# Relative attention: later half's transfers in two parts, unused cells set once, probability scratch in turns

## The edit

For t = 1, each of the four transfers is made in two parts. The first part holds rows 0 to 63 and leaves out 64 of their 256 columns; the second holds rows 64 to 127 whole. The left-out cells of the two odd score tiles are set to the large negative number and those of the odd probability tile to zero, once, by GpSimd at the start of the stage; the left-out cells of the probability scratch are zeroed among the fills of the layer norm ahead. The probability scratch has room for two sequences, used in turns, where it had room for all eight. The counts that semaphores wait for follow the number of parts.

```diff
@@ -1102,35 +1102,54 @@
 
 
 class RelativeScratch:
+
+
     def __init__(self, core):
         nc = core.nc
         self.core = core
         self.PITCH = [2 * P, S + P]
         self.W = [P, S]
         self.Z = [P, P - 1]
+        self.TRIM = P // 2
         self.scores = [nc.dram_tensor(f"rel_scores{t}", (2, QB, HB, P * self.PITCH[t]), F32).ap() for t in range(TB)]
-        self.probs = [nc.dram_tensor(f"rel_probs{t}", (B, H, self.Z[t] + P * self.W[t]), F32).ap() for t in range(TB)]
-
-    def view(self, of, offset, pitch, cols, heads=HB):
-        return bass.AP(tensor=of.tensor, offset=of.offset + offset, ap=[[pitch, P], [of.shape[-1], heads], [1, cols]])
+        self.probs = [nc.dram_tensor(f"rel_probs{t}", (2, H, self.Z[t] + P * self.W[t]), F32).ap() for t in range(TB)]
+
+    def parts(self, t):
+        if t == 0:
+            return [(slice(0, P), 0)]
+        return [(slice(0, P // 2), self.TRIM), (slice(P // 2, P), 0)]
+
+    def view(self, of, offset, pitch, rows, cols, heads=HB):
+        return bass.AP(tensor=of.tensor, offset=of.offset + offset + rows.start * pitch,
+                       ap=[[pitch, rows.stop - rows.start], [of.shape[-1], heads], [1, cols]])
 
     def scores_write(self, n, blk, t):
-        return self.view(self.scores[t][n % 2, blk], 0, self.PITCH[t], self.W[t])
+        return [(rows, slice(cut, self.W[t]), self.view(self.scores[t][n % 2, blk], cut, self.PITCH[t], rows, self.W[t] - cut))
+                for rows, cut in self.parts(t)]
 
     def scores_read(self, n, blk, t):
-        return self.view(self.scores[t][n % 2, blk], P - 1, self.PITCH[t] - 1, self.W[t])
+        return [(rows, slice(0, self.W[t] - cut),
+                 self.view(self.scores[t][n % 2, blk], P - 1, self.PITCH[t] - 1, rows, self.W[t] - cut))
+                for rows, cut in self.parts(t)]
 
     def probs_write(self, n, blk, t):
-        return self.view(self.probs[t][n, blk * HB:(blk + 1) * HB], self.Z[t], self.W[t], self.W[t])
+        return [(rows, slice(0, self.W[t] - cut),
+                 self.view(self.probs[t][n % 2, blk * HB:(blk + 1) * HB], self.Z[t], self.W[t], rows, self.W[t] - cut))
+                for rows, cut in self.parts(t)]
 
     def probs_read(self, n, blk, t):
-        return self.view(self.probs[t][n, blk * HB:(blk + 1) * HB], 1 - t, self.W[t] + 1, self.W[t])
+        return [(rows, slice(cut, self.W[t]),
+                 self.view(self.probs[t][n % 2, blk * HB:(blk + 1) * HB], 1 - t + cut, self.W[t] + 1, rows, self.W[t] - cut))
+                for rows, cut in self.parts(t)]
 
     def preload(self):
         fill = self.core.fill
-        later = [(self.view(self.scores[t][par, blk], self.W[t], self.PITCH[t], P),
+        whole, first = slice(0, P), slice(0, P // 2)
+        later = [(self.view(self.scores[t][par, blk], self.W[t], self.PITCH[t], whole, P),
                   fill[:, 0:1, :].to_broadcast([P, HB, P])) for par in range(2) for blk in range(QB) for t in range(TB)]
-        return later + [(self.probs[t][:, :, 0:self.Z[t]].rearrange("b h z -> (b h) z"), fill[:, 1, 0:self.Z[t]])
+        later += [(self.view(self.probs[1][par, blk * HB:(blk + 1) * HB], self.Z[1] + S - self.TRIM, S, first, self.TRIM),
+                   fill[0:P // 2, 1:2, 0:self.TRIM].to_broadcast([P // 2, HB, self.TRIM])) for par in range(2) for blk in range(QB)]
+        return later + [(self.probs[t][:, :, 0:self.Z[t]].rearrange("b h z -> (b h) z"), fill[0:2 * H, 1, 0:self.Z[t]])
                         for t in range(TB)]
 
 
...
@@ -1197,6 +1216,11 @@
         def exists(u):
             return 0 <= u < NU
 
+        def parts(u):
+            return len(scratch.parts(place(u)[2]))
+
+        PARTS = [sum(parts(v) for v in range(u)) for u in range(NU + 1)]
+
         def by_head(tile, u):
             return tile[:, 0:size(u)].rearrange("p (h s) -> p h s", h=2 * NJ)
...
@@ -1215,25 +1239,35 @@
                     wait_rel_moved(sp, u)
                     if u >= 2 * QB * TB:
                         old = u - 2 * QB * TB
-                        sp.wait_ge(dist_in[old % SLOTS].sem, dist_in[old % SLOTS].at(16 * (old // SLOTS + 1)))
-                    sp.dma_start(scratch.scores_write(*place(u)), by_head(dist[:, u % DIST_SLOTS], u)).then_inc(dist_out.sem, 16)
+                        sp.wait_ge(dist_in[old % SLOTS].sem, dist_in[old % SLOTS].at(16 * parts(old) * (old // SLOTS + 1)))
+                    for rows, cols, to in scratch.scores_write(*place(u)):
+                        sp.dma_start(to, by_head(dist[:, u % DIST_SLOTS], u)[rows, :, cols]).then_inc(dist_out.sem, 16)
 
                 def read_dist(u):
-                    sp.wait_ge(dist_out.sem, dist_out.at(16 * (u + 1)))
+                    sp.wait_ge(dist_out.sem, dist_out.at(16 * PARTS[u + 1]))
                     if u >= SLOTS:
                         sp.wait_ge(exped.sem, exped.at(u - SLOTS + 1))
-                    sp.dma_start(by_head(s_sb[:, u % SLOTS], u), scratch.scores_read(*place(u))).then_inc(dist_in[u % SLOTS].sem, 16)
+                    if u == 1:
+                        sp.wait_ge(edges.sem, edges.at(2))
+                    for rows, cols, of in scratch.scores_read(*place(u)):
+                        sp.dma_start(by_head(s_sb[:, u % SLOTS], u)[rows, :, cols], of).then_inc(dist_in[u % SLOTS].sem, 16)
 
                 def write_probs(u):
                     sp.wait_ge(exped.sem, exped.at(u + 1))
-                    sp.dma_start(scratch.probs_write(*place(u)), by_head(p_sb[:, u % P_SLOTS], u)).then_inc(probs_out.sem, 16)
+                    if u >= 2 * QB * TB:
+                        old = u - 2 * QB * TB
+                        done = shifted_in[old % SHIFT_SLOTS]
+                        sp.wait_ge(done.sem, done.at(16 * parts(old) * (old // SHIFT_SLOTS + 1)))
+                    for rows, cols, to in scratch.probs_write(*place(u)):
+                        sp.dma_start(to, by_head(p_sb[:, u % P_SLOTS], u)[rows, :, cols]).then_inc(probs_out.sem, 16)
 
                 def read_probs(u):
-                    sp.wait_ge(probs_out.sem, probs_out.at(16 * (u + 1)))
+                    sp.wait_ge(probs_out.sem, probs_out.at(16 * PARTS[u + 1]))
                     if u >= SHIFT_SLOTS:
                         sp.wait_ge(s_transposed.sem, s_transposed.at(QUADS[u - SHIFT_SLOTS + 1]))
                     done = shifted_in[u % SHIFT_SLOTS]
-                    sp.dma_start(by_head(shifted[:, u % SHIFT_SLOTS], u), scratch.probs_read(*place(u))).then_inc(done.sem, 16)
+                    for rows, cols, of in scratch.probs_read(*place(u)):
+                        sp.dma_start(by_head(shifted[:, u % SHIFT_SLOTS], u)[rows, :, cols], of).then_inc(done.sem, 16)
 
                 for to, of in first_loads:
                     sp.dma_start(to, of).then_inc(first_loaded.sem, 16)
...
@@ -1259,6 +1293,11 @@
                 nc.gpsimd.memset(v_sb[:], 0.0)
                 pool.wait_ge(ones_filled.sem, ones_filled.at(1))
                 nc.gpsimd.memset(ones[:, 1], 0.0).then_inc(constants.sem, 1)
+                first = slice(0, P // 2)
+                for r in range(1, SLOTS, TB):
+                    ins = nc.gpsimd.memset(by_head(s_sb[:, r], 1)[first, :, S - scratch.TRIM:S], NEG)
+                ins.then_inc(edges.sem, 1)
+                nc.gpsimd.memset(by_head(shifted[:, 1], 1)[first, :, 0:scratch.TRIM], 0.0).then_inc(edges.sem, 1)
                 for u in range(NU):
                     pool.wait_ge(topped.sem, topped.at(u + 1))
```

More of the change, by code:

```diff
@@ L1168, in relative_attention @@
         first_loaded, loaded = st.count("first_loaded"), st.count("loaded")
-        ones_filled, constants = st.count("ones_filled"), st.count("constants")
+        ones_filled, constants, edges = st.count("ones_filled"), st.count("constants"), st.count("edges")
         q_done, k_done, v_done = st.count("q_done"), st.count("k_done"), st.count("v_done")
@@ L1252, in _ @@
                 sp.wait_ge(loaded.sem, loaded.at(16 * len(loads)))
-                for done in shifted_in:
-                    sp.wait_ge(done.sem, done.at(16 * NU // SHIFT_SLOTS))
+                for r, done in enumerate(shifted_in):
+                    sp.wait_ge(done.sem, done.at(16 * parts(r) * NU // SHIFT_SLOTS))
             @block.gpsimd
@@ L1330, in shifted_transposes @@
                     done = shifted_in[u % SHIFT_SLOTS]
-                    pe.wait_ge(done.sem, done.at(16 * (u // SHIFT_SLOTS + 1)))
+                    pe.wait_ge(done.sem, done.at(16 * parts(u) * (u // SHIFT_SLOTS + 1)))
                     if quad >= 1:
@@ L1461, in move_dist @@
                     if u >= DIST_SLOTS:
-                        act.wait_ge(dist_out.sem, dist_out.at(16 * (u - DIST_SLOTS + 1)))
+                        act.wait_ge(dist_out.sem, dist_out.at(16 * PARTS[u - DIST_SLOTS + 1]))
                     nc.scalar.copy(dist[:, u % DIST_SLOTS, 0:size(u)].rearrange("p (j a) -> p j a", j=NJ),
@@ L1469, in exponentiate @@
```

(6 more changed lines are left out.)

## The program it belongs to

```python
x = x + _L0_attn_ref(_layernorm(x), w_attn, w_proj, embk, embv)

def _L0_attn_ref(x, w_attn, w_proj, embk, embv):
    ...
    rel = jnp.tril(idx[:, None] - idx[None, :])
    rk = embk[rel]
    rv = embv[rel]
    att = jnp.einsum('bhtd,bhsd->bhts', q, k) * scale + jnp.einsum('bhtd,tsd->bhts', q, rk)
    att = jnp.where(causal[None, None], att, -jnp.inf)
    att = jax.nn.softmax(att, axis=-1)
    y = jnp.einsum('bhts,bhsd->bhtd', att, v) + jnp.einsum('bhts,tsd->bhtd', att, rv)
    y = y.transpose(0, 2, 1, 3).reshape(B, T, C)
    return y @ w_proj
```

## Where the time went without the edit

| what | before |
|---|---|
| median of three runs | 2583.03 us |
| the profiled execution, its own time | 2599.18 us |
| its span in the trace | 2597.3 us |
| TensorE matmul busy over the span | 2256.7 us (87%) |
| mean granted TensorE clock, share of full | 0.912 |
| main DMA queue, share of 16 engines' span | 31.3% |
| the four large transfers of t = 1 | 16 each, 1024 KB, 7.4 to 9.4 us to landing |

### One profiled run, no edit

The page is one execution under the profiler, slowest core; times in us unless marked ns, Lnnn a source line. Parts: engine busy times, 40 slices in busy tenths (PEclk is TensorE's granted clock), DMA queues, the critical chain, the costliest instruction groups (busy, mean ns, idle before and its releaser), DMA issues. The chain is left out here.

```text
span 2597.3 us, 44686 instructions
## 1 busy us (share of the span) xinstructions
PE 2256.7 (87%) x18264; PEld 1658.1 (64%) x18264; DVE 1317.8 (51%) x1685; ACT 1003.5 (39%) x1749; POOL 474.0 (18%) x328
## 2 busy tenths in 40 slices
PE   5899979999888889978987699997899897799994
PEld 3566656667565653333455599996666665699993
DVE  3455537776776862237777422223677586311114
ACT  2566645520444434521165112111565564233331
POOL 1322311020321000001100122221344200122221
PEclk7899999999898879978998699998899998699996
DMA  6999960010000010005100566664000002455542
GB/s 206 318 324 328 330 185 17 1 34 1 26 2 19 1 50 1 1 0 127 38 1 3 231 226 221 217 228 159 10 2 2 18 1 82 179 184 183 183 148 101
DMA packets 209062, 284.79 MB, mean 110 GB/s; under 512 B 18496, under 2 KB 190160, under 8 KB 197216
## 3 DMA queue, kind: packets, MB, share of 16 engines
q1 hardware_dynamic: 201376, 261.48, 31.3%
q0 software_dynamic: 7488, 20.46, 2.3%
HBM read 201.56 MB, written 71.17 MB: 105 GB/s over the span
## 5 line engine op out<-in xcount | busy, mean ns | idle before, releaser
L2415 PE MATMUL psum<-L_ffn_tile_in,L_ffn_first 128*128 128x128 f32 x2964 | 347.5, 277 | 0.0
L2415 PEld LDWEIGHTS psum<-L_ffn_tile_in,L_ffn_first 128*128 128x128 f32 x2964 | 341.2, 194 | 0.1
L2453 PE MATMUL psum<-L_ffn_second,L_ffn_places 128*128 x1092 | 248.8, 379 | 1.2 <-DVE L_ffn_tile_out L2739 0.7
L2453 PEld LDWEIGHTS psum<-L_ffn_second,L_ffn_places 128*128 128x128 f32 x1092 | 201.5, 190 | 26.2 <-issue 2.0
L624 ACT COPY L_xattn_probsT<-psum 77x512 f32<-77x512 f32 x256 | 135.8, 578 | 88.2 <-PE psum L503 88.2
L2557 ACT ACTIVATE L_ffn_places<-psum,L_ffn_first 128x128 f32<-128x128 f32 x312 | 89.2, 369 | 189.5 <-PE psum L2415 189.5
L2377 POOL DMA_INDIRECT L_ffn_out_rows<-L_ffn_tile_out,L_ffn_put_at x78 | 77.0, 987 | 437.3 <-ACT L_ffn_tile_out L2564 224.5
L503 PE MATMUL psum<-identity,L_xattn_probs 128*77 128x128 f32 x1024 | 142.2, 283 | 15.6 <-ACT L_xattn_probsT L624 15.6
L2739 DVE TENSOR_SCALAR L_ffn_tile_out<-psum,L_ffn_slot 128x256 f32<-128x256 f32 x39 | 18.9, 484 | 248.7 <-PE psum L2453 248.7
L503 PEld LDWEIGHTS psum<-identity,L_xattn_probs 128*77 128x77 f32 x1024 | 119.0, 152 | 35.6 <-ACT L_xattn_probs L617 18.5
L1265 POOL TENSOR_TENSOR L_attn_scores<-L_attn_scores,L_attn_max 128x1024 f32<-128x1024 f32 (+1 forms) x32 | 87.8, 2750 | 234.3 <-DVE L_attn_max L1530 234.3
(11 more groups left out here) (439 smaller groups left out, 4493.5 us busy)
## 6 DMA issues: line engine op xcount, KB each, us to landing
L_ffn_first<-in_L_ffn_first SPq DMA_DIRECT2D x39, 1408.0 KB, 6.5
L_ffn_first<-in_L_ffn_first SPq DMA_DIRECT2D x39, 1028.0 KB, 4.9
rel_scores<-L_attn_by_distance SPq DMA_DIRECT2D x16, 1024.0 KB, 9.4
L_attn_scores<-rel_scores SPq DMA_DIRECT2D x16, 1024.0 KB, 7.7
rel_probs<-L_attn_probs SPq DMA_DIRECT2D x16, 1024.0 KB, 8.5
L_attn_probs_by_distance<-rel_probs SPq DMA_DIRECT2D x16, 1024.0 KB, 7.4
L_attn_lagged<-L_attn_projected SPq DMA_DIRECT2D x64, 140.0 KB, 3.2
rel_scores<-L_attn_by_distance SPq DMA_DIRECT2D x16, 512.0 KB, 8.8
```

What stands on the lines that cost most here:

```text
L2415: mm = nc.tensor.matmul(ps[:, bank, o:o + P], first[:, i % W1_BUFS, src[k]:src[k] + P], xT[:, i % 2, k, :], start=(k == 0), stop=(k == KT ...
L2453: mm = nc.tensor.matmul(ps[:, Y_BANK, 0:D], h[:, i % 2, m, :], second[:, bass.ds(e * (MT * D) + m * D, D)], start=(m == 0), stop=(m == MT ...
```

## Measured

The edit cost 1.4% of the run time.

The changed kernel is slower: 2625.95 us median (four runs, 2624.71 to 2630.13) against 2584.07 us (2574.09 to 2585.53) for the kernel before, measured again beside it. The ratio is 1.0145, 95% interval 1.0106 to 1.0183 (the two medians divided give 1.0162). The profiled execution has a span of 2622.9 us.

A forecast was written before the change was run, and what follows sets the result against it. It took the transfers as the limit of the stage from about 80 to 345 us, with TensorE right behind. A gain of 0.7 us per pair times 14 pairs gave 10 us, so 2573 us, range 2561 to 2586.

The forecast's parts named there:

- DMA is the limit here.: Stage from about 80 to 345 us: transfers bound it, main queue 108% occupied over 210 us, moving 68.25 MB.
- The later-half transfers lose an eighth of their cells, 8.3% of the pair's bytes; a fixed cost per row makes it 5%.: Later-half transfers: 0.52 of 6.29 MB per pair goes, 1.6 us at the mean rate, nearer 1.0 us with the row cost.
- the discount: Later-half transfers: row count stays and each row has a fixed cost, so the saving is nearer 5% than 8.3%.
- the swing of the rate from 258 to 371 GB/s: Stage's transfers: low end read as 512-byte rows, high end as 1,024-byte rows, hence a fixed cost per row.
- The four more issues per pair have slack, some 0.4 us each.: Stage's queue: four more issues per pair of units, some 0.4 us each, on a queue that has slack.
- the sum that gave 2573: Whole kernel: 0.7 us per pair times 14 pairs, 10 us of gain expected, giving 2573 us.
- A part on 64 partitions moves at a lower rate; 1 us more per pair, 2597 us.: Split later-half transfers: strongest way to a slower kernel, near 2597 us; slower by over 0.5% got 0.11.
- TensorE is right behind, so about 0.7 us per pair can be had.: Stage: TensorE becomes the limit after 1 to 2 us of each 20, leaving about 0.7 us gain per pair.
- the three windows: Stage's 20 us windows at full granted clock: TensorE busy 18.66, 19.77 and 17.62 us, read as 1 to 2 left.
- The further fills and the scratch in turns cost little.: Two small GpSimd fills, four layer-norm scratch fills stand against the gain; scratch in turns waits only for reads long landed.

## Review

### Why the prediction missed

I forecast 2573 us, 10 faster, between 2561 and 2586. Measured were 2626 us against 2584, 42 slower, beyond the range and on the other side.

**The main cause.** Two transfers in turn, one on partitions 0 to 63 and one on 64 to 127 of SBUF, move at a lower rate than one over all 128, and the change turned every later-half transfer into such a pair. With the split alone, at full width, the kernel took 2655.8 us against 2580.5, and the stage's rate over 210 us fell from 327 to 270 GB/s. With the same number of transfers of the same bytes, but one in the even and one in the odd partitions, it took 2578.7 us at 329 GB/s. Where even and odd partitions held neighbouring rows of HBM it took 2583.4 us; where partitions 0 to 63 held every second row of HBM it took 2651.3, both beside 2581.7 for the kernel before.

**"DMA is the limit here."** Right. When the rate fell at a queue as full as before, the time from first to last read of scores grew from 291.7 to 324.0 us.

**"The later-half transfers lose an eighth of their cells, 8.3% of the pair's bytes; a fixed cost per row makes it 5%."** The bytes were right; the discount does not show in the changed kernel. Between the split at full width and the changed kernel, 353.5 and 324.0 us from first to last read of scores, the trim took off 29.5 us, which is 8.3%. But it came off a time that the split had first raised by 61.8 us. That is the net of the stretch: 61.8 lost, 29.5 won back. For transfers over all 128 partitions the discount is open: with every later-half transfer cut to 192 columns in one part, a mean packet of 631 in place of 755 bytes, 16% less, took 34.7 in place of 40.1 ns of an engine, 13% less, but on a queue that no longer was the limit. The reading behind the discount, that the swing of the rate from 258 to 371 GB/s is one of row sizes, was not tested.

**"The four more issues per pair have slack, some 0.4 us each."** The slack was there. The step that failed is what this one left out: the sum that gave 2573 priced the split by its issues alone and put the loss of rate of the halves at nothing. The number of DMAs did prove free, as by even and odd partitions there were as many, at 2578.7 us. The loss of rate measured 4.0 us per pair of units (an early and a later unit), 61.8 us over 15.5 pairs. With the trim a pair took 20.9 us in place of 18.8, where the sum had 0.7 less.

**"A part on 64 partitions moves at a lower rate; 1 us more per pair, 2597 us."** The mechanism was named, as the way to a slower kernel, but with too small a price, and slower by over 0.5% got a chance of only 0.11. The split costs 4.0 us per pair, and with the trim 2.1 were left. With the whole-width split a pair took 22.8 us where it took 18.8. If the early half's third of the bytes takes a third of the 18.8 us in both, the later half's share grew from 12.5 to 16.5 us: an estimate of 76% of the full rate for two halves in a row. No row gave the price, and the 1 us stood without one.

The Trainium skill, page "SBUF — State Buffer", section "Door 1: The DMA port swizzle (why `[64,N]` ≈ `[32,N]`)", says that the DMA bandwidth depends on how many of 16 SBUF ports the partitions reach, and that partitions 0 to 63 reach 8 of them; it gives 196 GB/s for them and 328 for all 128, at 1 MiB. The runs agree on the direction, with 270 against 329 GB/s where a third of the bytes still went in whole transfers. By the same section's formula even partitions reach all 16 ports, and the run with even and odd partitions agrees, at 329 GB/s. The port itself was not seen, nor how the rows were shared out among the DMA engines; the runs show only that the set of partitions decides.

**"TensorE is right behind, so about 0.7 us per pair can be had."** Right in kind and size, as far as another kernel can show it, though the reading behind it was loose: the three windows leave 1.3, 0.2 and 2.4 us of 20, not 1 to 2. With every later-half transfer cut to 192 columns but in one part, DVE's 39.4 us of waiting for the read fell to 2.9, TensorE was busy 203.02 of 210 us, and the stretch became 12.1 us shorter, 0.8 per pair, for twice the cut in bytes.

**"The further fills and the scratch in turns cost little."** Right for the scratch. The three small fills by GpSimd (not two) were done by 38.2 us, well ahead of the first read of scores at 49.8. The four fills of scratch had no figure in the sum. The first write of scores moved from 42.1 to 46.6 us: SyncE asks for the weights of the stage behind these fills, and in all eight kernels the first write goes out 11.0 to 12.7 us after it asks for them. With the transfers whole and all else of the change kept, the kernel took 2586.0 us against 2580.5, interval 0.9996 to 1.0041.

### What to carry to other kernels

Before you cut a transfer in parts, look which partitions each part touches: a part over alternate partitions moved at the full rate, a part over one half of them did not, though bytes, row lengths and number of transfers were the same. Here a trim of 8.3% of the bytes could not pay for a split that cost a fifth of the time (61.8 of 291.7 us). And when a transfer's bytes are cut, ask which engine is next: here 16.7% fewer bytes shortened the stretch by 4%.

### What the hardware showed that I had not expected

- Two transfers of half the size for each later-half one, over even and odd partitions, cost nothing on the one queue: 2578.7 against 2580.5 us, although an issue of the read of scores takes SyncE 0.58 us in the median where it took 0.36, and a later unit has eight issues in place of four.
- With the transfers in halves the time followed the bytes: 8.3% fewer bytes, 8.3% less time, with the same number of rows.
- TensorE's granted clock fell in the stage where it came to wait for data: its mean over 130 to 340 us was 1.00 before, 0.96 in the changed kernel and 0.93 with the two whole parts. Windows of 4 us of the changed kernel; the columns are the window, its length, busy us and instructions of TensorE's matmuls, its weight loads, DVE, ScalarE and GpSimd, then the granted clock, the DMA share and GB/s:

```profile
156.00:160.00 4.00, 4.00 (x53) 2.77 (x52) 3.93 (x4) 2.53 (x4) 3.56 (x2) 1.00 1.07 270
168.00:172.00 4.00, 1.34 (x9) 0.72 (x10) 2.34 (x2) 0.47 (x1) 0.00 (x0) 0.66 1.06 284
172.00:176.00 4.00, 4.00 (x12) 3.07 (x12) 3.37 (x2) 0.59 (x1) 0.55 (x1) 0.50 1.00 256
176.00:180.00 4.00, 4.00 (x82) 2.88 (x82) 0.96 (x1) 3.17 (x5) 3.06 (x1) 0.99 0.97 265
```

TensorE was fully busy at 1.00 (2.4 GHz) up to 160 us, then waited in pieces, the longest 3.3 us for the scores' tile, and was busy 1.34 of 4 us between 168 and 172; there the clock fell, was 0.50 (1.2 GHz) from 172 to 176, and back after. Whether this added time beside the transfers was not separated.

- The rest of the launch has a scatter of its own: the instructions behind the stage are the same in all eight kernels, and in the profiled executions they took 2195.9 to 2199.3 us in five, at a mean granted clock of 0.92, and 2206.2 to 2212.0 us in three, at 0.91.
